# Loading and norming the first attention stage in the order of need

**Trace summary.** The page is one execution under the profiler, slowest core; times in us unless marked ns, Lnnn a source line. Parts: engine busy times, 40 slices in busy tenths (PEclk is TensorE's granted clock), DMA queues, the critical chain, the costliest instruction groups (busy, mean ns, idle before and its releaser), DMA issues.

```text
span 2138.6 us, 39948 instructions
## 1 busy us (share of the span) xinstructions
PE 1974.4 (92%) x13904; PEld 1137.9 (53%) x13904; DVE 1591.4 (74%) x4107; ACT 1358.4 (64%) x3945; POOL 205.6 (10%) x209
## 2 busy tenths in 40 slices
PE   3888999999999999999975898999899999999778
PEld 2554444466666666666633455444455555555444
DVE  6777555787777777777767677767898988988773
ACT  3875211387777777777743675434788888888621
POOL 3872000000000000000000463000000000000020
PEclk8999999999999999999998898999999999999999
DMA  6320111134445444543431330111143333333200
GB/s 225 70 55 31 50 40 70 50 87 97 92 82 112 92 82 94 112 82 73 92 77 31 70 74 26 60 69 49 22 90 91 75 89 90 64 92 82 63 6 40
DMA packets 318935, 157.65 MB, mean 74 GB/s; under 512 B 309648, under 2 KB 309648, under 8 KB 311312
## 3 DMA queue, kind: packets, MB, share of 16 engines
q1 hardware_dynamic: 318736, 155.09, 30.8%
HBM read 77.44 MB, written 2.10 MB: 37 GB/s over the span
## 4 chain that ended last, share of the span: by engine, by line
PE 56%; DVE 26%; ACT 8%; issue 5%; POOL 3%; DMA 1%; SPq 0%; ACTq 0%; POOLq 0%; DVEq 0%
PE bank L727 53%; ACT hid L1674 4%; DVE masked L2225 3%; DVE hid L2266 3%; DVE wa_lo L1792 2%; DVE negmax L2229 2%; DVE oT_lo L2256 2%; DVE x L2238 2%; POOL pT L672 1%; DVE wo_lo L1792 1%; DVE negmax_n L1966 1%; ACT bd_hi L1551 1%; POOL qT_lo L672 1%; ACT k L1570 1%; DVE xnT_lo L1859 1%
## 5 line engine op out<-in xcount | busy, mean ns | idle before, releaser
L727 PE MATMUL bank<-xnT_hi,wa_hi 128*128 128x512 f16 x736 | 278.8, 379 | 4.8 <-PE bank L727 1.8
L727 PE MATMUL bank<-xnT_hi,wa_lo 128*128 128x512 f16 x736 | 278.8, 379 | 0.0
L727 PE MATMUL bank<-xnT_lo,wa_hi 128*128 128x512 f16 x736 | 278.8, 379 | 0.0
L727 PE MATMUL bank<-wo_hi,oT_hi 128*128 128x512 f16 x576 | 221.7, 385 | 30.4 <-DVE oT_lo L2256 29.2
L2266 DVE SCALAR_TENSOR_TENSOR hid<-probs,inv_total,hid 128x256 f16<-128x256 f32 (+1 forms) x512 | 180.0, 414 | 81.8 <-ACT hid L1674 81.8
L727 PE MATMUL bank<-wo_lo,oT_hi 128*128 128x512 f16 x576 | 221.3, 384 | 0.0
L727 PE MATMUL bank<-wo_hi,oT_lo 128*128 128x512 f16 x576 | 221.1, 384 | 0.0
L727 PE MATMUL bank<-wa_hi,xnT_hi 128*128 128x512 f16 (+3 forms) x640 | 203.0, 323 | 6.7 <-DVE hid L1928 2.6
L727 PE MATMUL bank<-wa_lo,xnT_hi 128*128 128x512 f16 (+3 forms) x640 | 202.7, 322 | 0.0
L727 PE MATMUL bank<-wa_hi,xnT_lo 128*128 128x512 f16 (+3 forms) x640 | 202.7, 322 | 0.0
L1633 ACT ACTIVATE probs<-bank,negmax,rms_r 128x256 f32<-128x256 f32 x256 | 141.2, 561 | 96.3 <-DVE negmax L2222 96.3
(11 more groups left out here) (257 smaller groups left out, 4821.7 us busy)
## 6 DMA issues: line engine op xcount, KB each, us to landing
raw<-in_w_qkv_dram SPq DMA_DIRECT2D x18, 1536.0 KB, 6.8
raw<-in_w_out_dram SPq DMA_DIRECT2D x18, 1024.0 KB, 5.2
raw<-in_w_ffn_dram SPq DMA_DIRECT2D x15, 1024.0 KB, 4.8
pT<-hid SPq DMA_TRANSPOSE x256, 3.1
raw<-in_w_ffn0d_dram SPq DMA_DIRECT2D x7, 512.0 KB, 3.5
x<-in_x_dram SPq DMA_DIRECT2D x4, 512.0 KB, 5.6
expert_b<-in_expert_b_dram SPq DMA_DIRECT2D x1, 2048.0 KB, 9.4
kT<-k SPq DMA_TRANSPOSE x128, 2.4
```

What stands on the lines that cost most here:

```text
L727: mm = pe.matmul(dst, l, r, start=start and k == 0, stop=stop and k == n - 1)
```

**Old kernel.**

| | before |
|---|---|
| time, median of 3 runs | 2141.24 us (2139.77 to 2141.53) |
| time of the profiled execution | 2140.43 us |
| its span in the profile | 2138.6 us |
| busy, share of the span | PE 92%, DVE 74%, ACT 64%, POOL 10% |
| mean granted TensorE clock | 0.973 |

**Task.**

```python
def _layernorm(x, axis=-1, eps=1e-05):
    m = jnp.mean(x, axis=axis, keepdims=True)
    v = jnp.var(x, axis=axis, keepdims=True)
    return (x - m) / jnp.sqrt(v + eps)

def _L0_xattn_ref(query, key, value, position_ids, Wq, Wk, Wv, Wo):   # x (8, 128, 512), 32 heads of 16, 8 KV heads
    q = jnp.einsum('bse,ef->bsf', query, Wq).reshape(nb, q_len, N_HEADS, HEAD_DIM).transpose(0, 2, 1, 3)
    k = jnp.einsum('bse,ef->bsf', key, Wk).reshape(nb, q_len, N_KV_HEADS, HEAD_DIM).transpose(0, 2, 1, 3)
    v = jnp.einsum('bse,ef->bsf', value, Wv).reshape(nb, q_len, N_KV_HEADS, HEAD_DIM).transpose(0, 2, 1, 3)
    cos, sin = _rope_cos_sin(position_ids)
    q = q * cos + _rotate_half(q) * sin
    k = k * cos + _rotate_half(k) * sin
    k = jnp.repeat(k, N_REP, axis=1)
    v = jnp.repeat(v, N_REP, axis=1)
    probs = jax.nn.softmax(jnp.einsum('bhqd,bhkd->bhqk', q, k) * scale, axis=-1)
    ctx = jnp.einsum('bhqk,bhkd->bhqd', probs, v)
    return jnp.einsum('bsf,fe->bse', ctx.transpose(0, 2, 1, 3).reshape(nb, q_len, N_HEADS * HEAD_DIM), Wo)
...
x = x + _L0_xattn_ref(_layernorm(x, axis=-1), ctx_4096, ctx_4096, itok_BxS2_0_2047, L0_xattn_Wq, ...)
x = x + _L0_ffn_ref(_layernorm(x, axis=-1), ...)
...
```

**Modification.** The loads are issued in another order: x tiles 0 and 1, the first weights, the identity part of the constants, the first half of the context, then the other x tiles, the second half of the context, and the rest of the constants. The 2 MB expert biases load in the third batch's steps, since their tile holds the first half of the context at first. Tiles 0 and 1 form a norm group of their own. Tile 0 is transposed and projected as soon as its own parts and the three weight pieces of the queries are split; tile 1 follows it. Tiles 2 to 7 are normed on ScalarE (`flow_norm`) instead of VectorE, through three slots, and are transposed and split in the steps j = -7 to -3, among the score maxima of batch 0. The statistics of tiles 2 to 5 move ahead of batch 0's rope, those of 6 and 7 behind the query part of it. The low part of the context is made in four quarters on GpSimd instead of two halves.

```diff
+START_TILES_AT = {1: (2,), 2: (3,), 3: (4, 5), 4: (6,), 5: (7,)}
...
 NARROW_LOADS = [{b: NUMBER[item] + 2 for item, b in t.items()} for t in (
-    {("w_out0", 0): 3, ("w_ffn0", 0): 5}, {("w_out2", 0): 3, ("w_ffn2", 0): 5})]
+    {("w_qkv0", 0): 1, ("w_out0", 0): 3, ("w_ffn0", 0): 5}, {("w_out2", 0): 3, ("w_ffn2", 0): 5})]
...
-LN_GROUPS = [[(0, FIRST), (FIRST, B)], [(0, 4), (4, 6), (6, 7), (7, 8)], [(0, 4), (4, 8)]] + [[(0, FIRST), (FIRST, B)]] * 2 + \
+LN_GROUPS = [[(0, 2), (2, B)], [(0, 4), (4, 6), (6, 7), (7, 8)], [(0, 4), (4, 8)]] + [[(0, FIRST), (FIRST, B)]] * 2 + \
...
 def flow_link(n, g):
-    return 0 if n == 2 else 1 + g
+    return {0: 0, 2: 1}.get(n, 2 + g)
...
-        ctx_raw = [bd_hi[:, :, :].rearrange("p a b -> p (a b)").bitcast(F32), probs[:, :, :].rearrange("p a b -> p (a b)")]
+        ctx_raw = [expert_b[:, 0:4, :].rearrange("p a b -> p (a b)"), probs[:, :, :].rearrange("p a b -> p (a b)")]
...
         xn_slot = [xn[:, 0, :], xn[:, 1, :], hid[:, 0, :], hid[:, 1, :]]
+        start_slot = [xn[:, 0, :], xn[:, 1, :], masked[:, :]]
...
         def ln_bank(n, b):
+            if n == 0:
+                return bank[(O, Y, S1)[b % 3]]
...
         x_loaded = [sem(f"x_loaded{i}") for i in range(4)]
-        const_loaded, expert_b_loaded, pos_loaded, wgate2_loaded = (
-            sem(n) for n in ("const_loaded", "expert_b_loaded", "pos_loaded", "wgate2_loaded"))
+        queries_split = sem("queries_split")
+        ident_loaded, const_loaded, expert_b_loaded, pos_loaded, wgate2_loaded = (
+            sem(n) for n in ("ident_loaded", "const_loaded", "expert_b_loaded", "pos_loaded", "wgate2_loaded"))
...
         def _(sp):
             sp.dma_start(pos[:, :], ins["pos"]).then_inc(pos_loaded, 16)
-            for q in range(4):
+            def load_x(q):
                 sp.dma_start(x[:, 2 * q:2 * q + 2, :], ins["x"][:, 2 * q:2 * q + 2, :]).then_inc(x_loaded[q], 16)
+            load_x(0)
             sp.dma_start(raw[:, 0, :], ins["w_qkv0"][0]).then_inc(raw_loaded[0], 16)
-            sp.dma_start(const[:, :], ins["const"]).then_inc(const_loaded, 16)
+            sp.dma_start(const[:, 0:P], ins["const"][:, 0:P]).then_inc(ident_loaded, 16)
+            sp.dma_start(ctx_raw[0], ins["ctxT"][0]).then_inc(ctx_loaded[0], 16)
+            for q in range(1, 4):
+                load_x(q)
+            sp.dma_start(ctx_raw[1], ins["ctxT"][1]).then_inc(ctx_loaded[1], 16)
+            sp.dma_start(const[:, P:NCONST], ins["const"][:, P:NCONST]).then_inc(const_loaded, 16)
...
-            for h in range(2):
-                sp.dma_start(ctx_raw[h], ins["ctxT"][h]).then_inc(ctx_loaded[h], 16)
...
                     turn_narrow(n, b)
+                    if n == 0 and b == 2:
+                        sp.wait_ge(ctx_split, 2)
+                        sp.dma_start(expert_b[:, :, :], ins["expert_b"]).then_inc(expert_b_loaded, 16)
+                        sp.dma_start(wgate2[:, :], ins["wgate2"]).then_inc(wgate2_loaded, 16)
...
                 load_item(k)
-                if k == 2:
-                    sp.dma_start(expert_b[:, :, :], ins["expert_b"]).then_inc(expert_b_loaded, 16)
-                    sp.dma_start(wgate2[:, :], ins["wgate2"]).then_inc(wgate2_loaded, 16)
...
             def zeros(n):
-                pool.wait_ge(ln_T, (4 * n + 1) * B)
+                if n == 1:
+                    pool.wait_ge(ln_T, (4 * n + 1) * B)
...
-            def ctx_low(h):
+            def ctx_low(q):
+                h, at = q // 2, q % 2 * 2 * P
                 pool.wait_ge(ctx_hi_split, h + 1)
-                pool.tensor_tensor(ctxT_lo[:, :, h * 512:(h + 1) * 512], ctx_raw[h].rearrange("p (c t) -> p c t", c=DC),
-                                   ctxT_hi[:, :, h * 512:(h + 1) * 512], ALU.subtract).then_inc(ctx_split, 1)
+                pool.tensor_tensor(ctxT_lo[:, :, q * 2 * P:(q + 1) * 2 * P],
+                                   ctx_raw[h].rearrange("p (c t) -> p c t", c=DC)[:, :, at:at + 2 * P],
+                                   ctxT_hi[:, :, q * 2 * P:(q + 1) * 2 * P], ALU.subtract).then_inc(ctx_split, 1)
...
                     ctx_low(1)
+                    ctx_low(2)
+                    ctx_low(3)
...
-            pool.wait_ge(const_loaded, 16)
-            pool.tensor_copy(ident_16[:, :], ident)
...
             ones(0)
+            zeros(0)
+            pool.wait_ge(ident_loaded, 16)
+            pool.tensor_copy(ident_16[:, :], ident)
             ctx_low(0)
-            pool.wait_ge(ctx_split, 1)
-            zeros(0)
...
             def turn_tile(n, b):
                 pe.wait_ge(ln_norm, n * B + b + 1)
-                if n in (1, 5):
+                if n == 0:
+                    if b >= 3:
+                        pe.wait_ge(ln_lo, b - 2)
+                elif n in (1, 5):
...
                     pe.wait_ge(ln_lo, n * B + b - 3)
-                slot = (xn_slot if n in (1, 5) else flow_slot)[b % 4]
+                slot = start_slot[b % 3] if n == 0 else (xn_slot if n in (1, 5) else flow_slot)[b % 4]
...
                 def proj_kv(b, chunks=(0, 1, 2, 3)):
-                    if n == 0 and b % 4 == 0 and chunks[0] == 0:
-                        pe.wait_ge(ctx_split, b // 4 + 1)
+                    if n == 0 and b % 2 == 0 and chunks[0] == 0:
+                        pe.wait_ge(ctx_split, b // 2 + 1)
...
                             pe.wait_ge(nb_max_rows_act, BB)
-                    if b == 0 and e == 2:
+                    if n == 1 and b == 0 and e == 2:
...
                         proj_q(0, (2 * b - 6, 2 * b - 5))
-                    if b == 5 and n == 1:
+                    if b == 5:
...
                 if n == 0:
-                    normed(0)
-                    for b in (3, 4):
-                        early(b)
+                    turn_tile(0, 0)
+                    pe.wait_ge(queries_split, 1)
+                    proj_q(0, (0, 1, 2, 3))
+                    turn_tile(0, 1)
+                    weights("w_qkv0", 0)
...
                         turn_max(f)
+                    if n == 0 and b < 0:
+                        for t in START_TILES_AT.get(g, ()):
+                            turn_tile(0, t)
...
-            pe.wait_ge(const_loaded, 16)
+            pe.wait_ge(ident_loaded, 16)
...
-            def flow_norm(n, g):
-                lo, hi = LN_GROUPS[n][g]
+            def flow_norm(n, g, only=None):
+                lo, hi = only or LN_GROUPS[n][g]
...
                 for b in range(lo, hi):
-                    if b >= 4:
+                    if n == 0:
+                        if b >= 3:
+                            act.wait_ge(ln_T, b - 2)
+                    elif b >= 4:
                         act.wait_ge(ln_T, n * B + b - 3)
-                    act.activation(flow_slot[b % 4], x[:, b, :], ACT.Identity, bias=ln_b[:, b:b + 1],
+                    act.activation(start_slot[b % 3] if n == 0 else flow_slot[b % 4], x[:, b, :], ACT.Identity, bias=ln_b[:, b:b + 1],
...
                     if J == 0:
-                        act.wait_ge(ctx_split, 2)
+                        act.wait_ge(ctx_split, 4)
...
                 k_part(0)
+                if n == 0:
+                    inverse_roots(0, 1)
+                    ctx_high(1)
+                    flow_norm(0, 1, (2, 5))
...
                         soft(j)
+                    if n == 0 and b < 0:
+                        for t in START_TILES_AT.get(g, ()):
+                            tile_high(0, t)
+                            if t + 3 < B:
+                                flow_norm(0, 1, (t + 3, t + 4))
...
             act.preload_act_table_set(LOG_EXP)
+            inverse_roots(0, 0)
...
             high(0, 1)
-            inverse_roots(0, 0)
+            tile_high(0, 0)
...
             high(0, 3)
-            inverse_roots(0, 1)
             ctx_high(0)
-            for b in range(B):
-                tile_high(0, b)
-            ctx_high(1)
+            tile_high(0, 1)
...
                     op.then_inc(split_done, 1)
+                elif k == 0 and p == 2:
+                    op.then_inc(queries_split, 1)
...
                     dve.wait_ge(w_turned, 16 * (n // 4 + 1) * UNITS)
-                slot = (flow_slot if n == 2 else xn_slot)[b % 4]
+                slot = start_slot[b % 3] if n == 0 else (flow_slot if n == 2 else xn_slot)[b % 4]
...
                                   -float(np.float32(3.1415925)), ALU.min, ALU.max).then_inc(angles, 1)
+            def rope_factors():
...
                 if rope:
+                    low_part(0, 1)
+                    tile_stats(6, x_loaded[3], 16)
+                    tile_stats(7, x_loaded[3], 16)
...
                 kv_low(0)
+                if n == 0:
+                    variances(0, 1)
+                    flow_roots(0, 1)
...
                         q_part(p)
+                    if n == 0 and b < 0:
+                        for t in START_TILES_AT.get(g, ()):
+                            low_part(0, t)
...
             rope_tables()
```

(27 more changed lines are left out.)

**Predicted.** A chain from loads to softmax was taken to bound the first 60 us, no engine being full. Scores moving from 44.6 to 30 us, less 4.5 returned among the maxima, gave 10 us: predicted 2131 us, range 2126 to 2137.

**Outcome.** Change in run time: -0.38%.

| | before | after |
|---|---|---|
| time, median of 11 runs each | 2139.99 us (2139.57 to 2142.34) | 2131.93 us (2129.26 to 2137.80) |
| ratio of the two | | 0.9962, 95% interval 0.9954 to 0.9970 |
| span of the profiled execution | 2138.6 us | 2127.5 us |
| its own time | 2140.43 us | 2129.26 us |
| first weights landed | 13.35 us | 9.37 us |

What follows compares the result with a forecast made beforehand.

Steps and rivals of the forecast that it cites:

- The main mechanism: First 60 us: a chain from loads to softmax sets the end; what it loses, the end should lose, 10 us.
- The landing of the weights: Start of the loads: with 1.57 MB less ahead at 334 GB/s, first weights land near 8.7 us instead of 13.35.
- The start of the projection: Tile 0's first projection: 6 us for weight pieces and one tile's split, start near 14.5 us, 15.6 earlier.
- The first scores: Batch 0's score steps, behind projection and turning DMAs: start near 30 us instead of 44.58.
- One microsecond from the turning DMA: DMAs that transpose queries and keys: free of the expert load, they give 1 us back before the scores.
- The price of tiles 2 to 7 among the maxima: Batch 0's score maxima: low parts and transposes of tiles 2 to 7 return 4.5 us of the gain.
- context, statistics: Behind tile 0's projection start: the order of context, tile statistics (0.64 us each) and the rest costs about 2 us more.
- The other side: Score steps: tiles' work in series, 17 us against 14.6 gained, time 2146 us; held unlikely, chance of slower 0.06.

**Why the prediction of 2131 us came out, and which step of it failed.**

The kernel took 2131.93 us, inside the predicted range of 2126 to 2137. The main mechanism held, but a wait on the way to the scores was put at nothing, and another term was too large. The forecast was a gain of 10 us, and 8.06 were measured. That the time came within 1 us of 2131 is partly luck: the forecast was taken off a median of three runs (2141.24 us), and the median of eleven was 1.25 us lower.

**Main cause.** Tile 0's first projection no longer waits for the norms of all eight tiles: it started at 13.82 us instead of 29.93, and of those 16.1 us 8.34 were left at the first softmax (45.17 against 53.51). At a table load of ScalarE near 400 us the lead was 9.73 us (394.31 against 404.04). The medians differ by 8.06 us, or 0.38%; that this lies so near the 8.34 is in part chance, as the runs of the kernel after alone spread over 8.5 us.

The two halves of the change do not count alike. With the new schedule and the old order of loads the first softmax began at 49.54 us, 3.97 us of the 8.34, and the kernel took 2134.05 us, a ratio of 0.9972. With the new order of loads and the old schedule it began at 57.89 us, and the kernel took 2143.00 us, a ratio of 1.0013: a little slower than before, since all eight tiles were still needed and the last ones landed later. With both the ratio was 0.9962. So the order of loads pays only with the new schedule.

**The landing of the weights.** Forecast for 8.7 us, from 1.57 MB less ahead of them at 334 GB/s; it was 9.37. The step held within 0.7 us.

**The start of the projection.** Forecast for 14.5 us (6 us after the weights; 8.7 and 6 make 14.7), measured 13.82, 4.45 us after the weights. This step held.

**The first scores: the step that failed.** They were forecast near 30 us and began at 32.71. The prediction followed the path of tile 0 alone and put the wait on tiles 2 to 7 at nothing, but TensorE's list has the transpose of tile 2 ahead of the first scores, and tile 2 needs the roots of its norm. These are four VectorE operations on 128 x 6 numbers, which take 0.17 us each; three of them took 1.88, 2.04 and 2.04 us, each until a GpSimd quarter of the context's low part had ended. With GpSimd held back until the roots were done, they took 0.17 us, the first scores began at 30.76 us, and the kernel took 2127.26 us (ratio 0.9937, interval 0.9922 to 0.9952); its profiled execution, the slowest of six, had lost that lead over the kernel after at the table load of ScalarE near 400 us (394.28 against 394.31). From the issue of the first turn (the DMA that transposes batch 0's queries) to the scores it was 8.57 us in the kernel after (24.14 to 32.71), and 5.8 where the keys release the scores, so the wait cost about 2.8 us: without it the scores would have begun near 29.9 us (estimated, 24.14 + 5.8), as forecast. The Trainium skill's page "SBUF — State Buffer", section "Who interferes with whom", has VectorE instructions with two SBUF inputs contend with a GpSimd instruction that reads SBUF, the later one being blocked until the other ends. The trace agrees: the three roots have both inputs in SBUF, each starts just behind a quarter and ends with it, while beside quarters, with GpSimd held back, a rope product (0.41 us) and a low part (0.69 us), with one input in PSUM, kept their usual durations. In these runs operations on one SBUF tensor waited too: two norms of 128 x 512 in the kernel before took 3.53 us, and 0.99 once the GpSimd work was moved behind them, and one operation on 128 x 64 numbers took 2.15 us beside a quarter instead of 0.18.

**One microsecond from the turning DMA.** The prediction counted 1 us back because the load of the expert biases no longer runs beside the DMA that transposes queries and keys. No run shows that. In the kernel before, from the first turn's issue to the scores it was 5.8 us (38.79 to 44.58); with GpSimd held back, where the keys release the scores, it was again 5.8 (25.00 to 30.76).

**The price of tiles 2 to 7 among the maxima.** Forecast at 4.5 us; it was 3.33 (8.83 us from the first score to the last maximum, against 5.50). Of the six low parts four stood between the maxima, at 0.6 us each, 2.4 in all. The first stood ahead of the first maximum, which began 1.57 us after the first score instead of 0.62, 0.95 more. The last came after the last maximum and cost nothing there.

**The rest of the 16 us.** 16.1 - 8.34 = 7.8 us went. Between the projection and the scores 4.24 were lost (18.89 against 14.65 us): 1.46 up to the issue of the first turn (10.32 against 8.86 us), where the prediction had counted 2 for context, statistics (0.64 us each; six in 3.66 us make 0.61) and the rest, and 2.78 behind it, the wait. Among the maxima it was 3.33, and 0.2 behind them. So two misses offset each other in part: scores 2.7 us later than forecast, maxima 1.2 us cheaper. With the measured sizes the sum is 8.5 us at the last maximum and 8.3 at the first softmax, and not 10.

**The other side.** The way to a slower kernel that the prediction named, all six tiles in series in the score steps at 17 us, did not occur (3.33 us, as above): norms, transposes and splits overlapped on ScalarE, TensorE and VectorE. Its price was wrong too: 17 us against 14.6 gained makes 2143.6 us, not 2146.

What stays open: how the lead at the start becomes the difference in time. From the first softmax to the end the profiled executions took from 2081.6 us (the new loads alone) to 2088.1 (GpSimd held back). The times go with the granted clock: nine of the eleven runs of the kernel after had a mean of 0.976 to 0.978 and took 2129.26 to 2133.07 us; the other two had 0.973 and 0.972 and took 2137.37 and 2137.80 us, 2 to 3 us under the median before. Of 29 runs of the kernel before on the other chip, 25 had 0.971 to 0.974, and all spread over 9.9 us. So part of the gain by the medians goes along with a higher clock. The start has a share in that: from 0 to 30 and from 30 to 60 us the granted clock was 0.91 and 0.86 before, 0.98 and 0.91 after. No run isolates the rest.

**What to carry to other kernels.**

Reorder loads and work together: an earlier landing is worth nothing while the first consumer still waits for something that now lands later. When small work is moved off the path, see which instruction in the other engine's list still stands ahead of the next result; the moved work binds there. In these traces a VectorE operation that took ten times its usual duration was waiting for GpSimd, so compare its duration with that of the same operation elsewhere, and see which GpSimd instruction ends with it. And follow a lead beyond the stretch where it was won: here one of 1.67 us at the first softmax was 0.03 us by 394 us.

**What the runs showed of the hardware that was not expected.**

A blocked VectorE instruction counts as busy. The view of the stretches (columns: PE, PEld, DVE, ACT, POOL busy, granted clock, DMA share, GB/s) has for 24.0 to 31.5 us of the kernel after:

```profile
24.00:31.50 7.50, 0.00 (x0) 0.00 (x0) 6.81 (x7) 2.78 (x4) 6.68 (x5) 0.80 0.55 105
```

VectorE looks 91% busy (6.81 of 7.50 us) with seven instructions, of which three spent 1.7 to 1.9 us each waiting.

The granted clock does not tell all of TensorE's speed at its first use. In the kernel after, the projection's twelve 512-column products begin at 13.82 us; in the stretch from 14 to 18 us the granted clock reads 1.00, yet the products there take 0.63 us and follow each other every 0.43, as at the lower level of 1.2 GHz; from 18.40 us on they take 0.38 us. TensorE had done only tile 0's transposes before. This projection took 4.98 us, and 3.42 in the chain of the kernel before, whose TensorE had just transposed eight tiles. There too the first four products, from 29.93 us on, followed each other every 0.43 us, but the granted clock read 0.50 from 26 to 30 us and 0.79 from 30 to 34.

```profile
14.00:18.00 4.00, 4.00 (x10) 1.36 (x9) 3.97 (x10) 1.30 (x1) 2.13 (x1) 1.00 1.03 422
...
18.40 0.38 PE L744 MATMUL bank<-wa_hi,xnT_lo 128*128 128x512 f16 x1
```
